# Token split and routing moved to earlier expert slots on three engines in an attention and mixture-of-experts block

### What does this kernel compute?

```python
t = t + _moe(_ln_t(t))          # t: tokens after the attention half
# _moe(tokens):
logits = tokens @ router_w.T                       # 8 experts
rw, re = jax.lax.top_k(softmax(logits), 2)
rw = rw / jnp.maximum(rw.sum(-1, keepdims=True), 1e-12)
combine = zeros((N, 8)).at[arange(N)[:, None], re].set(rw)
out = tokens
for e in range(8):
    h = gelu(tokens @ w1[e] + b1[e])
    y = h @ w2[e] + b2[e]
    out = out + combine[:, e:e + 1] * y
```

### Which lines change?

In the expert half three engines take parts of the side work earlier in their lists. ScalarE makes the high half of the tokens of group g+2 before the high part of expert 6, the tanh in slot e = 1 (was 2), the high part of the weights in e = 3 (was 4). VectorE sums the logits ahead of the low part of the group before and sorts them in e = 0, chooses in e = 1, makes the weights in e = 2 and their parts in e = 3, and makes the low half of the tokens ahead of `low_part(it, u, 6)`. TensorE transposes the weights in e = 3 (was 4). No operation is added or removed.

```diff
--- before.py
+++ after.py
@@ -644,18 +644,18 @@
                 for e in range(EXPERTS):
                     act.wait_ge(h_ready, after(it, u, EXPERTS, e + 1))
                     nc.scalar.activation(hidden(e), hidden(e), ACT.Gelu, bias=b1_col[:, e:e + 1]).then_inc(act_ready, 1)
+                    if e == 7 and span.next2:
+                        tokens_hi(it, u + 2)
                     if span.follows or e >= 1:
                         high_part(it, u, e - 1, span.first and e - 1 < RING_H)
                     if e == 0 and span.first:
                         tokens_hi(0, 1)
-                    if e == 2 and span.next1:
+                    if e == 1 and span.next1:
                         margin_tanh(it, u + 1)
-                    if e == 4 and span.next1:
+                    if e == 3 and span.next1:
                         weights_hi(it, u + 1)
                     if e == LAG and span.follows:
                         result_out(it, u - 1)
-                    if e == 7 and span.next2:
-                        tokens_hi(it, u + 2)
 
             nc.scalar.preload_act_table_set("gelu_and_others")
             act.wait_ge(dve_setup, DVE_SETUP_ALL)
@@ -975,8 +975,8 @@
                     if e == 5 and span.next3:
                         stats_in(it, u + 3)
                         dve.wait_ge(norm2_step, after(it, u + 2, 2, 2))
-                    if e in (1, 2) and span.next1:
-                        routed(it, u + 1, (1, 5)[e - 1])
+                    if e == 1 and span.next1:
+                        routed(it, u + 1, 5)
                     dve.wait_ge(act_ready, after(it, u, EXPERTS, e + 1))
                     if e % 2 == 0:
                         dve.wait_ge(spread_in[e // 2], it * 32 + (u + 1) * 16)
@@ -985,32 +985,32 @@
                     if e in (0, 1) and span.follows:
                         dve.wait_ge(lo_pool, after(it, u - 1, LO_POOL, e + 5))
                     nc.vector.tensor_tensor(scaled_by(e), hidden(e), spread[:, e, :], ALU.mult).then_inc(scaled_ready, 1)
+                    if e == 0 and span.next1:
+                        sum_logits(it, u + 1)
+                        routed(it, u + 1, 1)
                     if e == 0 and span.follows:
                         low_part(it, u, -1)
                     if e == 0 and span.next1:
-                        sum_logits(it, u + 1)
+                        sort_logits(it, u + 1)
                     if e == 1 and span.next1:
-                        sort_logits(it, u + 1)
+                        choose_two(it, u + 1)
                     if e == 2 and span.next1:
-                        choose_two(it, u + 1)
+                        route_weights(it, u + 1)
+                    if e == 2 and span.next3:
+                        token_stats(it, u + 3, 0, 2)
                     if e == 3 and span.next1:
-                        route_weights(it, u + 1)
-                    if e == 3 and span.next3:
-                        token_stats(it, u + 3, 0, 2)
-                    if e == 4 and span.next1:
                         whole_weights(it, u + 1)
+                        weights_lo(it, u + 1)
                     if e == 4 and span.next3:
                         token_stats(it, u + 3, 2, COLS)
-                    if e == 4 and span.next1:
-                        weights_lo(it, u + 1)
                     if e == 5 and span.next3:
                         token_moments(it, u + 3, False)
                     if e == 6 and span.follows:
                         finish(it, u - 1, isinstance(it, int) and 2 * it + u < 3)
+                    if e == 7 and span.next2:
+                        tokens_lo(it, u + 2)
                     if e == 7:
                         low_part(it, u, 6)
-                    if e == 7 and span.next2:
-                        tokens_lo(it, u + 2)
 
             whole_weights(0, 0)
             weights_lo(0, 0)
```

### What does the profiler show before the change?

The page is one execution under the profiler, slowest core; times in us unless marked ns, Lnnn a source line. Parts: engine busy times, 40 slices in busy tenths (PEclk is TensorE's granted clock), DMA queues, the critical chain, the costliest instruction groups (busy, mean ns, idle before and its releaser), DMA issues.

```text
span 1054.8 us, 27850 instructions
## 1 busy us (share of the span) xinstructions
PE 991.2 (94%) x8961; PEld 765.1 (73%) x8961; DVE 786.5 (75%) x2194; ACT 755.5 (72%) x1379; POOL 601.0 (57%) x530
## 2 busy tenths in 40 slices
PE   4799999999999999999987899999999999999998
PEld 2477777777777777777765677777777777777776
DVE  4577777777877787777776677777777777777775
ACT  2477777777787777777766577777777777777776
POOL 5424353443525344353422678877788777787775
PEclk9899999999999999999999799999999999999999
DMA  3544445344453534445340465445554555544553
GB/s 98 136 110 105 123 99 128 91 119 112 98 134 96 120 101 109 123 99 127 82 112 4 167 188 160 152 162 184 188 158 151 163 184 188 160 152 161 184 188 115
DMA packets 68814, 140.52 MB, mean 133 GB/s; under 512 B 11760, under 2 KB 18608, under 8 KB 68784
## 3 DMA queue, kind: packets, MB, share of 16 engines
q1 hardware_dynamic: 68080, 139.94, 46.9%
q10 hardware_dynamic: 704, 0.20, 0.1%
HBM read 79.52 MB, written 9.96 MB: 85 GB/s over the span
## 4 chain that ended last, share of the span: by engine, by line
PE 67%; DVE 13%; issue 6%; ACT 5%; DMA 5%; SPq 3%; DVEq 1%; ACTq 0%; POOL 0%
PE bank L1042 10%; PE bank L1044 8%; PE bank L1043 8%; PE bank L1304 6%; PE bank L1091 6%; PE bank L1082 5%; PE bank L1074 5%; PE bank L1108 5%; PE bank L1094 5%; ACT bank L646 3%; SPq L272 2%; DMA spread<-comb_rows 2%; DVE scaled_h L987 2%; PE bank L1146 2%; DVE t_lo L792 2%
## 5 line engine op out<-in xcount | busy, mean ns | idle before, releaser
L470 POOL TENSOR_TENSOR scaled_lo<-scaled_h,scaled_hi 128x512 fp32r<-128x512 f32 x192 | 245.4, 1292 | 107.7 <-ACT scaled_hi L636 107.3
L646 ACT ACTIVATE bank<-bank,b_col 128x512 f32<-128x512 f32 x256 | 169.6, 663 | 113.9 <-PE bank L1044 112.0
L405 POOL TENSOR_TENSOR rstd<-var_eps,pow_half 128x4 f32<-128x4 f32 x32 | 32.6, 1019 | 293.6 <-DVE var_eps L715 293.6
L1042 PE MATMUL bank<-t_hi,w_hi 128*128 128x512 f32 x448 | 194.7, 435 | 3.6 <-DVE t_lo L728 2.5
L987 DVE TENSOR_TENSOR scaled_h<-bank,spread 128x512 f32<-128x512 f32 x192 | 132.0, 688 | 88.3 <-ACT bank L646 58.0
L1043 PE MATMUL bank<-t_lo,w_hi 128*128 128x512 f32 x448 | 178.3, 398 | 0.0
L1044 PE MATMUL bank<-t_hi,w_lo 128*128 128x512 f32 x448 | 178.1, 398 | 0.0
L740 DVE TENSOR_REDUCE row_max<-bank 128x8 bf16<-128x1024 f32 x128 | 155.9, 1218 | 27.9 <-PE bank L1074 27.9
L548 ACT ACTIVATE prob<-bank 128x1024 f32<-128x1024 f32 x128 | 131.0, 1024 | 38.4 <-PE bank L1082 38.3
L734 DVE TENSOR_TENSOR qk_parts<-bank,qk_parts 128x512 bf16<-128x512 f32 x128 | 88.3, 690 | 77.5 <-ACT qk_parts L525 77.5
L525 ACT ACTIVATE qk_parts<-bank 128x512 bf16<-128x512 f32 x128 | 76.7, 599 | 83.7 <-PE bank L1044 79.8
(11 more groups left out here) (117 smaller groups left out, 2111.1 us busy)
## 6 DMA issues: line engine op xcount, KB each, us to landing
spread<-comb_rows SPq DMA_DIRECT2D x128, 512.0 KB, 5.4
stack<-qk_parts SPq DMA_DIRECT2D x384, 128.0 KB, 2.4
xres<-in_x_dram SPq DMA_DIRECT2D x32, 256.0 KB, 2.8
out_dram<-result SPq DMA_DIRECT2D x32, 256.0 KB, 6.4
comb_t<-comb_rows SPq DMA_DIRECT2D x64, 32.0 KB, 1.8
comb_rows<-comb_parts SPq DMA_DIRECT2D x32, 48.0 KB, 1.6
stack<-max_t SPq DMA_DIRECT2D x64, 4.0 KB
w_raw<-in_L_ffn_w_dram SPq DMA_DIRECT2D x1, 512.0 KB
```

The source lines that it names most:

```text
L470: nc.gpsimd.tensor_tensor(scaled_lo[:, e % RING_H, :], scaled_h[:, e % RING_H, :], scaled_hi[:, e % RING_H, :].bitcast(F32), ALU.subtract) ...
L646: nc.scalar.activation(hidden(e), hidden(e), ACT.Gelu, bias=b1_col[:, e:e + 1]).then_inc(act_ready, 1)
L1042: nc.tensor.matmul(dst, lhs_hi, rhs_hi, start=True, stop=False)
```

### What were the times without the change?

| what | value |
|---|---|
| median of 3 runs | 1052.21 us (1051.07 to 1053.17) |
| the profiled execution's own time | 1056.76 us |
| its span | 1054.8 us |
| busy: TensorE, VectorE, ScalarE, GpSimd | 94%, 75%, 72%, 57% |
| granted TensorE clock, mean | 0.989 |
| window 703 to 735 us: TensorE, VectorE, ScalarE, GpSimd busy | 30.39, 24.52, 24.30, 25.52 of 32.00 us, clock 1.00 |
| router's first matmul in two slots that follow each other | 700.60 and 715.20 us |
| starts of three matmuls in a row of 128x512 (706.01, 706.24; 704.63, 704.85, 705.08) | 0.22 to 0.24 us apart |
| mean of one high part (line 636), of one 128x512 scaling (line 987) | 625 ns, 688 ns |

### What did the forecast say?

TensorE was taken to set the expert half's pace; +0.17 +0.35 -0.32 = +0.2 us a slot, taken as 0.17, gives +5.3 us over 31 slots: 1057.5 us, between 1049 and 1061.5, chance of slower 0.61.

### Faster or slower?

Change in run time: +0.46%.

| | before | after |
|---|---|---|
| median | 1052.66 us of 6 runs | 1057.10 us of 6 runs (1056.30 to 1060.21) |
| ratio | | 1.0046, 95% interval 1.0031 to 1.0061 |
| span of the profiled execution | 1054.8 us | 1054.4 us |
| slots 4 to 31 of the expert half, by the start of their bias product | 406.72 us | 409.79 us |
| the 24 slots of these with two to a loop pass, mean | 14.64 us | 14.75 us |

The kernel became 0.46% slower. The two spans don't show it, because the profiled execution of before (1056.76 us) took 4 us more than its median. In its first slots TensorE's granted clock stayed down longer than in the trace of the kernel after, and its first three slots took 2.2 us more.

A forecast was written before the change was run, and what follows sets the result against it.

The forecast's parts named there:

- loses time at two places: Expert half, TensorE: 0.32 us lost before the router and 0.78 us before the weights' transpose, together 1.10 us a slot.
- The token split removes the router's wait: Before the router: one operation of about 0.60 us leaves the chain ahead of it, so TensorE's 0.32 us wait goes.
- The weights' transpose is wanted 4.48 us after the router's start: TensorE after up(3): transpose wanted 1.39 us sooner, its input ready at 5.43 us; wait 0.95 instead of 0.78, +0.17 us.
- A second wait of about 0.35 us: TensorE after up(4): result's transpose wanted after 1.84 us, ScalarE needs 2.16; with an open weight load about +0.35 us.
- no wait of TensorE hangs on them: Expert half: earlier weights bring the spread rows sooner, but this was claimed to end no wait of TensorE.
- The sum, +0.20 us a slot: Whole slot: +0.17 +0.35 -0.32 = +0.2 us, taken as 0.17; over 31 slots +5.3 us.

### Why was the prediction right, and which of its terms were off?

The expert half works through 32 groups of 512 tokens; one group is a slot. In each slot TensorE also runs the router for the next group, transposes the routing weights that VectorE makes from its logits, and transposes the result of the group before, which ScalarE has copied. The change did two things with opposite signs. The token split makes the halves of the next tokens ahead of the low and high part of expert 6. The routing part moves the routing of the next group forward on VectorE and ScalarE, and TensorE's transpose of the routing weights from the fifth expert's place to the fourth's. The kernel became 0.46% slower (interval 0.31% to 0.61%); forecast was half a per cent, 1057.5 us, against 1057.10 us measured.

**The main cause** is that the routing part costs more than the token split gives back. With only the routing part the kernel took 1068.31 us (1.4% slower than before), a slot 0.53 us longer; with only the token split it took 1042.41 us (1.2% faster), a slot 0.37 us shorter. The routing part costs at two places. TensorE's transpose of the weights moved forward by more than VectorE's work that it waits for, so its wait grew by 0.20 us a slot. The larger item is a new wait of 0.33 us at the transpose of the result, since the first wait now lies too early to cover ScalarE's copy. With the transpose and the making of its parts put back to the fifth expert's place, and all else as changed, the first wait fell from 1.02 to 0.20 us, the second stayed (0.41 us), and the kernel took 1034.94 us, 22 us less than the changed one and 1.8% less than before.

Point by point, each as the prediction had it:

- *TensorE sets the pace, and loses time at two places in a slot of 14.6 us.* Held. Every change of these waits, in six kernels, moved the time of the slot the same way, with the clock at 1.00 throughout the stretch compared.
- *The token split removes the router's wait, 0.32 us.* The wait went, but the term was too small: the split alone shortened the slot from 14.64 to 14.27 us, and taking it out of the full change lengthened it by 0.42 us. The other tenth is a weight load. Where the router waited, its first load began with its first matmul, and the next product's matmul followed the router's start by 0.92 us; without the wait the load is done during the matmul before (load at 711.95, matmul at 712.18), and the distance is 0.81 us. The Trainium skill says on the page "TensorE: Matmul & The Clock Gate", section "Step-by-step: what each phase is for", that the next tile's weights are loaded while the present matmul runs; the trace agrees where nothing waits, and shows the load laid open where something does.
- *The weights' transpose is wanted 4.48 us after the router's start and served after 5.43, a wait of 0.95 us instead of 0.78.* In one slot it was wanted after 4.36 us, since the router's own block had become 0.11 us shorter too, and served after 5.39, a wait of 1.03 us. Over 320 us of either trace the wait grew from 0.82 to 1.02 us in the mean (idle before it of 14.5 us in 22 slots and 18.1 in 21, and 0.16 us each), 0.20 us where 0.17 was forecast. VectorE's chain did end it: with the weights made one scaling (0.6 us) earlier, the slot became 0.52 us shorter and the kernel took 1042.56 us.
- *A second wait of about 0.35 us appears at the result's transpose, since the stall that hid ScalarE's copy now lies ahead of it.* It appeared: 0.33 us, and the transposes that follow take 0.41 us instead of 0.35 in the mean, 0.40 us in all. With the copy put one operation earlier this wait was gone, the other stayed, the slot was 0.38 us shorter and the kernel took 1045.08 us.
- *The weights, spread over the partitions by a trip through DRAM, come sooner, but no wait of TensorE hangs on them.* For this change none did: VectorE's wait for these rows, 13.8 us in 22 slots before, is gone. But the sum of the logits now stands right behind the scaling that needs them, and with the transpose put back it failed: there the rows came late, VectorE's first scaling waited 15.2 us in 22 slots, and my expectation for that run (1024 to 1032 us) was missed by 3 us.
- *The sum, +0.20 us a slot, taken as +0.17.* It was +0.11 (14.64 to 14.75 us in the loop). The waits and weight loads above add up to +0.19: 0.20 and 0.40 added, 0.41 removed. So the prediction's terms erred by up to 0.1 us and partly cancelled. Of the other -0.08, 0.06 us lies at the transpose of the weights and the bias product, a term that the prediction didn't have: one behind the other they took 0.51 us, apart they take 0.45 us. That the median came within 0.4 us of the forecast is in part luck. By +0.11 us over the 31 slots of the forecast the kernel would have lost 3.4 us; over slots 4 to 31 the traces show 3.1 us, and the medians differ by 4.4 us (interval 3.3 to 6.4 us), where the forecast had 5.3. The remaining 1.3 us isn't located, as the one trace of before has a slow start of the expert half (the clock at half, 1.2 GHz, from about 580 to 590 us and in part to 595, after a stretch in which TensorE was busy 5.8 of 10 us).

Each engine works off its own list, so the place of a piece in the list counts twice: once for when it can start, and once for what it holds back. The Trainium skill, page "PSUM — Partial Sum Buffer", section "Engine vs sequencer instructions", calls the queues of ScalarE, VectorE and GpSimd strictly first in, first out; the traces agree in so far as the result's copy and the weights began right where the operation ahead of them in the list ended.

### What carries over to other kernels?

When a producer's chain and its consumer move forward together, work out both distances from the same mark. Here, counted from the router's start, the transpose was wanted 1.51 us sooner (two products, 1.39 us, and the router's shorter block) and the weights came only 1.26 us sooner, so the wait grew. Before moving a stall, look at what ran in its shadow on the other engines; whatever was hidden only by it becomes the next wait, and here that one cost more than the growth of the first. And a bundle of reorderings should be timed in parts, since a good part (-1.2%) can lie under a bad one (+1.4%).

### What did the runs show that was not expected?

A wait for an input of TensorE cost more here than its idle time. The weight load that is otherwise done in advance is laid open, about 0.1 us at the router (0.92 against 0.81 us to the next product) and 0.06 us at the result's transpose.

A DRAM trip can come onto the path when another wait goes. In the kernel before VectorE waited 13.8 us in 22 slots for the spread rows, and the slots stayed even, since its routing chain was held by a later wait, for a GELU. With the transpose put back the wait was of nearly the same size, 15.2 us, but the sum of the logits stood right behind it. The slot fell to 14.04 us and no longer was even: its slots lie between 13.65 and 14.31 us, against 14.65 to 14.82 in the changed kernel, where VectorE waits for no transfer. A slot lasted 14.38 us from router to router where the first scaling began 1.24 us after the router, and 13.78 us where it began after 0.63 us.
